# One branch around a whole attention stage, held twice in the program, instead of a branch in every tile

## The edit

The further branches are gone. Each engine reads one count, the largest of all batches, and takes one of two versions of its whole loop over the tiles: `stage(True)`, with the further work in every tile, or `stage(False)`, with four chunks. The long version stands first in the program, so that an engine that takes the short one jumps over it. Three loads that need no count are issued by SyncE ahead of its branch, in the order they had. GpSimd's program is the same.

```diff
-            more_n = sbp("more_n", [1, NT], I32)
+            more_n = sbp("more_n", [1, 1], I32)
...
-            def further(eng, counts, j):
-                return eng.If(counts[j] > FEW)
-            def load_counts(eng):
+            def either(eng, stage):
                 eng.wait_ge(order_ready, 2)
-                return [eng.value_load(more_n[0:1, j:j + 1], min_val=0, max_val=NCH) for j in range(NT)]
+                n = eng.value_load(more_n[0:1, 0:1], min_val=0, max_val=NCH)
+                with eng.If(n > FEW):
+                    stage(True)
+                with eng.If(n <= FEW):
+                    stage(False)
...
                     load_sure(sp, 0, 0)
-                    for j in range(NT):
-                        if j == 1:
-                            counts = load_counts(sp)
-                        if j + 1 < NT:
-                            if j >= 1:
+                    load_sure(sp, 1, 0)
+                    load_sure(sp, 0, 1)
+                    def stage(full):
+                        for j in range(1, NT):
+                            if j + 1 < NT:
                                 sp.wait_ge(scores_done, HB * j)
-                            load_sure(sp, j + 1, 0)
-                        if j >= 2:
-                            sp.wait_ge(pv_done, j - 1)
-                        load_sure(sp, j, 1)
-                        if j:
-                            load_further(sp, counts, j - 1)
-                    sp.wait_ge(scores_done, HB * NT)
-                    sp.dma_start(wqkv_sb[:, :, 0:2 * D], w_qkv[:, :, 0:2 * D]).then_inc(ld_wq, 16)
-                    load_further(sp, counts, NT - 1)
+                                load_sure(sp, j + 1, 0)
+                            if j >= 2:
+                                sp.wait_ge(pv_done, j - 1)
+                            load_sure(sp, j, 1)
+                            if full:
+                                load_further(sp, j - 1)
+                        sp.wait_ge(scores_done, HB * NT)
+                        sp.dma_start(wqkv_sb[:, :, 0:2 * D], w_qkv[:, :, 0:2 * D]).then_inc(ld_wq, 16)
+                        if full:
+                            load_further(sp, NT - 1)
+                    either(sp, stage)
...
-                    nc.vector.tensor_reduce(more_n[:], bank[0:1, 4, BC:BC + B].rearrange("o (j h) -> o j h", h=HB),
+                    nc.vector.tensor_reduce(more_n[:], bank[0:1, 4, BC:BC + B],
                                             AX_X, ALU.max).then_inc(order_ready, 1)
...
                     turn_tiles(pe, 0, 2)
-                    counts = load_counts(pe)
                     pe.wait_ge(order_ready, 4)
                     pe.wait_ge(xT_ready, NT)
                     pe.wait_ge(selw_ready, 3)
...
-                    def further_scores(j):
-                        with further(pe, counts, j):
+                    def stage(full):
...
+                        scores(0)
+                        for j in range(NT):
+                            if full:
+                                further_scores(j)
+                            if j + 1 < NT:
+                                scores(j + 1)
+                            attend(j)
...
```

More of the change, by code:

```diff
@@ L310, in wait_chunks, with load_further @@
                 pe.wait_ge(ld_kept[part][j % 2], 16 * (FEW - SURE) * HB * (j // 2 + 1))
[L312 to L324, removed]
+            def load_further(sp, j):
+                for turn in range(2 * HB):
+                    if turn:
+                        sp.wait_ge(r_scores[j] if turn <= HB else r_pv[j], turn if turn <= HB else turn - HB)
+                    half = turn % HB
+                    for c in range(FEW, NCH):
+                        r = sp.value_load(order[0:1, (HB * j + half) * NCH + c:(HB * j + half) * NCH + c + 1],
+                                          min_val=0, max_val=BC - 1)
+                        sp.dma_start(crest[:, c - FEW], ctx_both[bass.ds(r, 1)].rearrange("a p n -> p (a n)")
+                                     ).then_inc(r_load[j], 16)
+                sp.wait_ge(r_pv[j], HB)
             with nc.Block() as block:
@@ L396, in _ @@
                     copy_turned(act, 0, 2)
-                    counts = load_counts(act)
                     act.wait_ge(zeroed, 2)
[L399 to L426, removed]
@@ L427, in _ @@
-                    norm_root(act, NT - 1, ATT)
-                    keep_values(act, NT - 2, 5)
+                    def stage(full):
+                        for j in range(NT):
+                            b = j % 2
+                            act.wait_ge(nmax_ready, j + 1)
+                            if j >= 2:
+                                act.wait_ge(pT_done, j - 1)
+                            nc.scalar.activation(prob[:, b], bank[:, b], ACT.Exp, bias=nmax[:, j:j + 1], scale=SC_CTX,
+                                                 accum_out=rsum[:, j, 0:1]).then_inc(exp_ready, 1)
+                            if j >= 2:
+                                keep_values(act, j - 2, 5)
+                            if full:
+                                nc.scalar.activation(prest[:], bank[:, 2:5].rearrange("p b n -> p (b n)")[:, 0:REST * P],
+                                                     ACT.Exp, bias=nmax[:, j:j + 1], scale=SC_CTX,
+                                                     accum_out=rsum[:, j, 1:2]).then_inc(r_exp[j], 1)
+                                for g in range(0, REST, 4):
+                                    n = min(4, REST - g)
+                                    act.wait_ge(r_pT[j], g // 4 + 1)
+                                    nc.scalar.activation(prestT[:, g:g + n],
+                                                         bank[:, 5, 0:n * P].rearrange("p (c q) -> p c q", c=n),
+                                                         ACT.Copy).then_inc(r_copied[j], 1)
+                            if j >= 1:
+                                norm_root(act, j - 1, ATT)
+                            act.wait_ge(pT_done, j + 1)
+                            if j >= 2:
+                                act.wait_ge(pv_done, j - 1)
+                            nc.scalar.activation(probT[:, b], bank[:, 5].rearrange("p (c q) -> p c q", c=FEW),
+                                                 ACT.Copy).then_inc(pT_copied, 1)
+                            if j >= 1:
+                                keep_turned(act, j - 1)
+                        norm_root(act, NT - 1, ATT)
+                        keep_values(act, NT - 2, 5)
@@ L430, in _ @@
+                    either(act, stage)
                 @block.vector
@@ L480, in _ @@
                                           .broadcast_to([BC, B, FEW, S])).then_inc(selw_ready, 1)
-                    counts = load_counts(vec)
                     vec.wait_ge(order_ready, 4)
[L484 to L520, removed]
-                        readout(j)
-                        norm_tile(vec, j, ATT, ATT_STD, NT)
+                    def stage(full):
+                        def maxima(j):
+                            b = j % 2
+                            vec.wait_ge(scores_done, HB * (j + 1))
+                            nc.vector.tensor_reduce(rmax[:, j, 0:1], bank[:, b], AX_X, ALU.max).then_inc(max_ready, 1)
+                            vec.wait_ge(max_ready, j + 1)
+                            if full:
+                                vec.wait_ge(r_scores[j], HB)
+                                nc.vector.tensor_reduce(rmax[:, j, 1:2], bank[:, 2:5].rearrange("p b n -> p (b n)")[:, 0:REST * P],
+                                                        AX_X, ALU.max).then_inc(r_max[j], 1)
+                                vec.wait_ge(r_max[j], 1)
+                                nc.vector.tensor_tensor(rmax[:, j, 0:1], rmax[:, j, 0:1], rmax[:, j, 1:2], ALU.max
+                                                        ).then_inc(r_max[j], 1)
+                                vec.wait_ge(r_max[j], 2)
+                            nc.vector.tensor_scalar(nmax[:, j:j + 1], rmax[:, j, 0:1], -SC_CTX, None,
+                                                    ALU.mult).then_inc(nmax_ready, 1)
+                        def readout(j):
+                            vec.wait_ge(exp_ready, j + 1)
+                            if full:
+                                vec.wait_ge(r_exp[j], 1)
+                            nc.vector.tensor_reduce(rall[:, j:j + 1], rsum[:, j], AX_X, ALU.add).then_inc(gain_ready, 1)
+                            vec.wait_ge(gain_ready, 3 * j + 1)
+                            nc.vector.reciprocal(rinv[:, j:j + 1], rall[:, j:j + 1]).then_inc(gain_ready, 1)
+                            vec.wait_ge(gain_ready, 3 * j + 2)
+                            nc.vector.tensor_tensor(gain[:, j:j + 1], rinv[:, j:j + 1], anyv[:, j:j + 1],
+                                                    ALU.mult).then_inc(gain_ready, 1)
+                            vec.wait_ge(gain_ready, 3 * j + 3)
```

(170 more changed lines are left out.)

## What the kernel has to compute

```python
scores = jnp.einsum('bsd,bmd->bsm', layernorm(x), ctx) * 512 ** -0.5
scores = jnp.where(mask[:, None, :], scores, -1e30)
x = x + jnp.einsum('bsm,bmd->bsd', softmax(scores), ctx)   # 0 where a batch keeps no key
x = x + causal_attention(layernorm(x), w_qkv, w_out)        # 16 heads
x = x + moe(layernorm(x))                                   # 64 experts, 8 for each token
```

## The kernel as it stood

| | us |
|---|---|
| median of three runs (lowest, highest) | 414.38 (412.05, 418.42) |
| the profiled execution: time, span | 410.9, 409.2 |
| TensorE busy in the span | 363.7 |
| VectorE, ScalarE, GpSimd busy | 220.4, 183.0, 173.0 |

### One profiled run, no edit

How to read it: one execution, slowest core, us unless ns; L and a number is a source line. 1 busy time by engine, 2 the same in 40 slices (tenths; PEclk the granted TensorE clock), 3 DMA queues, 4 the chain that set the end, 5 groups by cost and what they waited for, 6 DMA issues and landing times.

```text
span 409.2 us, 9252 instructions
## 1 busy us (share of the span) xinstructions
PE 363.7 (89%) x2987; PEld 278.5 (68%) x2988; DVE 220.4 (54%) x597; ACT 183.0 (45%) x364; POOL 173.0 (42%) x191
## 2 busy tenths in 40 slices
PE   2367887889996996999999999999999999999966
PEld 2265452344555655489998898998999889999622
DVE  3503312203564365367997565666666566655575
ACT  9322235111532234445655555555655556767300
POOL 0877730020000001336866566565756656665300
PEclk9989999899996699899999999999999999999999
DMA  6897745079966411129899999999999973225796
GB/s 230 290 324 241 227 157 207 2 246 422 415 198 251 155 51 54 38 63 338 315 330 335 330 334 316 317 316 319 313 313 322 308 276 90 78 79 182 255 398 241
DMA packets 34990, 99.02 MB, mean 242 GB/s; under 512 B 9449, under 2 KB 9577, under 8 KB 34810
## 3 DMA queue, kind: packets, MB, share of 16 engines
q1 hardware_dynamic: 21978, 77.47, 53.6%
q0 software_dynamic: 12960, 20.89, 15.4%
HBM read 97.61 MB, written 17.01 MB: 280 GB/s over the span
## 4 chain that ended last, share of the span: by engine, by line
PE 32%; DMA 9%; issue 8%; POOL 8%; DVE 2%; ACT 1%; POOLq 0%; DVEq 0%; ACTq 0%
PE bank L1151 18%; PE bank L1158 6%; DMA gathered<-tokens,idx 6%; POOL rows L1120 4%; PE bank L1130 4%; POOL gathered L1115 3%; DMA places<-rows 2%; PE bank L1508 2%; PE bank L1104 2%; DMA rows<-eo,idx 2%; PE bank L1537 1%; DVE hid L1419 0%; ACT sil L1488 0%; DVE idx L1111 0%; DVE hid_hi L1422 0%
## 5 line engine op out<-in xcount | busy, mean ns | idle before, releaser
L1151 PE MATMUL bank<-slotT,places 128*128 128x112 f32 x1008 | 127.2, 279 | 1.1 <-ACT slotT L1498 0.5
L1151 PEld LDWEIGHTS bank<-slotT,places 128*128 128x128 f32 x1008 | 117.5, 192 | 2.2 <-issue 1.0
L1115 POOL DMA_INDIRECT gathered<-tokens,idx x65 | 65.1, 1002 | 64.2 <-DVE idx L1111 32.6
L1120 POOL DMA_INDIRECT rows<-eo,idx x65 | 67.7, 1042 | 27.4 <-issue 23.7
L1419 DVE TENSOR_TENSOR hid<-sil,bank 128x112 f32<-128x112 f32 x65 | 17.6, 271 | 65.5 <-ACT sil L1488 65.3
L1493 ACT ACTIVATE eo<-bank 112x512 f32<-112x512 f32 x65 | 38.8, 597 | 26.9 <-PE bank L1158 26.9
L1488 ACT ACTIVATE sil<-bank 128x112 f32<-128x112 f32 x65 | 17.1, 264 | 60.2 <-PE bank L1151 60.2
L1429 DVE TENSOR_TENSOR dn_lo<-places,dn_hi 128x512 fp32r<-128x512 f32 x63 | 43.2, 686 | 0.0
L1093 DVE TENSOR_TENSOR pick<-slot,posp 128x448 bf16<-128x448 bf16 x64 | 39.2, 614 | 0.9 <-DVE over_slot L1349 0.9
L1483 ACT ACTIVATE dn_hi<-places 128x512 fp32r<-128x512 f32 x63 | 39.7, 630 | 0.0
L1130 PEld LDWEIGHTS bank<-ident,gathered 112*128 112x128 f32 x260 | 29.9, 141 | 12.6 <-DMA gathered<-tokens,idx 4.6
(11 more groups left out here) (209 smaller groups left out, 498.8 us busy)
## 6 DMA issues: line engine op xcount, KB each, us to landing
places<-in_w_expert SPq DMA_DIRECT2D x63, 768.0 KB, 7.8
places<-rows SPq DMA_DIRECT2D x7, 1024.0 KB, 8.2
cbuf<-in_ctx_both SPq DMA_DIRECT2D x16, 256.0 KB, 3.3
places<-in_ctx_both SPq DMA_DIRECT2D x16, 256.0 KB, 3.3
places<-in_w_qkv SPq DMA_DIRECT2D x1, 2048.0 KB, 8.7
last<-in_w_expert SPq DMA_DIRECT2D x2, 768.0 KB, 5.1
gathered<-tokens,idx POOLq DMA_INDIRECT x65, 6.2
rows<-eo,idx POOLq DMA_INDIRECT x65, 6.9
```

What stands on the lines that cost most here:

```text
L1115: return nc.gpsimd.indirect_dma_start(gathered[0:slots, b], None, tokens, bass.IndirectOffsetOnAxis(ap=idx[0:slots, u, 0:1], axis=0), boun ...
L1120: return nc.gpsimd.indirect_dma_start(rows, bass.IndirectOffsetOnAxis(ap=idx[0:slots, u, 1:2], axis=0), eo[0:slots, b], None, bounds_check ...
L1151: ins = nc.tensor.matmul(bank[:, 2 + b, half * SL:(half + 1) * SL], gate_w(w, half, k), slotT[:, b, k], start=(k == 0), stop=(k == KD - 1))
```

## Forecast, written ahead of the run

The prediction took TensorE to bound the first stage: 4.94 us of idle time removed, less 0.5 us for GpSimd's gathers and 0.5 for hand-overs, about 4 us, takes 414.4 to 410.4 us, range 406 to 414.5.

## Timing with the edit

Slower: a run takes 1.0% more time than it did.

The changed kernel takes 418.31 us (median of 20 runs, 413.67 to 422.67) against 415.81 us for the kernel before (20 runs, 410.63 to 419.1). The ratio is 1.0102, 95% interval 1.0065 to 1.0140: one per cent slower, where one per cent faster was forecast. Ratios here leave disturbed runs out, so they can differ from the ratio of the medians beside them.

What follows compares the result with a forecast made beforehand.

Steps and rivals of the forecast that it cites:

- The longer jump is hidden in 3.81 us of waiting, if it costs what the first skip did: On TensorE ahead of the first scores: the added jump should be hidden while TensorE waits 3.81 us for the first gathered chunk.
- VectorE, ScalarE and SyncE have slack: At the added longer jump in the first stage: these three engines have slack too; no size was given.
- The removed idle time, 4.94 us, less 1 us, is gained, and the stages behind simply start earlier: TensorE's first stage: idle times of 2.38, 1.31 and 1.25 us at skipped branches go, bringing about 4 us.
- GpSimd's gathers take 0.5 us of it back: Third tile's scores: gathers of its columns don't get faster, so scores can't start before about 36.1 us; 0.5 us is lost.
- the first gap: TensorE's idle time of 2.38 us before the second tile's scores, read as code fetching after a jump and expected to go.
- Slower if the jump costs several times a short one and stalls ahead of the first scores: about 418 us: All engines stall ahead of the first scores, 4 us more than the hidden 3.8; slower by over 2% had chance 0.06.
- the old gaps: TensorE's idle times at skipped branches in the first stage, together 4.94 us, expected to go except for normal hand-overs.

## Looking back

### Why the prediction was wrong

**The main cause.** The kernel became one per cent slower (1.0102) because TensorE's only jump now stands in front of the first scores and takes 6.14 us there: the first scores start at 25.85 us instead of 21.26, and GpSimd, whose next gathers wait for them, stands idle for 5.17 us. The second block begins 3.1 us later. Moving TensorE's branch alone to an earlier idle time, with the jump no shorter, brought the first scores to 21.78 us and the kernel back to 0.9994 of the time before (interval 0.9941 to 1.0046). Delaying the first scores of the kernel before by 7.4 us, with its branches as they were, made it slower by 1.6% (four runs, interval 0.8 to 2.4%). So the delay is the cause, and the jump is the cause of the delay.

**"The longer jump is hidden in 3.81 us of waiting, if it costs what the first skip did."** This step failed, twice. The waiting was counted from the moment TensorE fell idle, but the branch is behind a wait and the read of the count: it starts at 19.3 us, and in the changed kernel's trace the last gather for the first scores had landed at 21.6 us, so 2.3 us could be hidden. And the cost was read from the idle time that the old skip left (2.38 us) instead of from the record of its branch (3.45 us). At 3.45 us the jump would have shown by some 1.2 us; it took 6.14 us.

Length is not what made it grow: taken at 9.3 us, where data kept the DMA engines 10% busy, the jump over the long version took 3.37 us, at the end of the stage 3.78 us, and at its place in the changed kernel, but with some chunk loads held back (60%), 4.34 us. The difference lies in the time until a 16 KB transfer of instructions begins: 3.80 us in the changed kernel, where the chunk loads kept the DMA engines full (102% of 16 engines by the queues' shares), 1.69 us with loads held back, 1.0 us in the two others. So the chunk loads have a part in it, as holding some back showed. That they are the whole reason was not shown: in the kernel before, the first skip's transfer began 0.88 us after its branch with the queues at 110%. "Runtime: NRT & Kernel Launch" of the Trainium skill, section "Instruction fetch mechanics", says that a taken branch to a target outside the two 16 KiB pages held forces a DMA fetch before execution goes on; the trace agrees, with a transfer of 16,384 bytes inside each of these four branches.

**"VectorE, ScalarE and SyncE have slack."** This held. ScalarE began its table load for the stage at 19.14 us, 0.5 us after its branch, and its first exponentials waited until 32.59 us; SyncE was past its branches at 28.8 us, and its next load had to wait for the first scores until 31.6 us.

**"The removed idle time, 4.94 us, less 1 us, is gained, and the stages behind simply start earlier."** The idle times went as foreseen, but no gain in time was shown to come of it. With the four-chunk version first the ratio is 0.9889, but it rests on four runs, and the medians, 414.14 and 413.69 us, agree. With no branch at all the kernel takes 1.0029 of the time before (interval 0.9988 to 1.0071). In its trace TensorE reaches the second tile's weighted sum sooner, waits there 2.44 us for GpSimd's gather and goes on at a lower granted clock, and the second block begins only 0.3 us earlier. With the branch moved ahead the second block did begin 2.75 us earlier in the trace, and the kernel still took 0.9994 of the time before; why the earlier start did not show there is open. With a third chunk buffer, so that the third tile's gathers need not wait for the first scores, and without a branch, the kernel takes 0.9840 of the time before, and the second block begins 4.8 us earlier than without a branch alone: 1.4 us of this are the second tile's sum that starts earlier, 3.4 us the higher clock in two sums.

**"GpSimd's gathers take 0.5 us of it back."** The mechanism was named, on the wrong gather and as a small term. It looked at the third tile's columns, with the start of their gathers fixed at 27.43 us. Their start is not fixed: they follow the end of the first scores, in the changed kernel at 32.44 us. And the second tile's rows stand behind them in GpSimd's order; these were what TensorE waited for, 3.57 us in the changed kernel. The term's own sum was off as well: it put the landing of 3.8 us behind the end of the issue, where the row counts from its start, so that the columns would be there at about 35.1 us and not 36.1; and 37.55 less the first gap of 2.38 is 35.2 us and not 35.9.

**"Slower if the jump costs several times a short one and stalls ahead of the first scores: about 418 us."** The kernel took 418.31 us, but the agreement of the numbers is luck. The case supposed a jump of 7.8 us, for its length, that stalls all engines, and nothing gained from the old gaps. The jump took 6.14 us, its length was not the reason, and of all engines it held up TensorE alone where it counted, by 4.6 us. What the forecast gave this case was 0.06, for slower by over 2%; and its range, 406 to 414.5, ended where the kernel before stood (414.38), so that it left a loss of one per cent no room.

**Left open.** It is not known why the jump waits 3.80 us for its transfer here and the first skip before 0.88 us, both with full queues, nor whether the granted clock follows the shorter wait. The third chunk buffer was not tried with the old branches in place, so how much of the gain of 1.6% needs the branches gone is open, and an exchange of GpSimd's order (the second tile's rows ahead of the third tile's columns) was not tried at all.

### What to carry to other kernels

Cost a branch by its own record on the sequencer, and by where it stands. Here a taken jump of 3.4 to 3.8 us cost nothing where the engine still had work queued or waited for something else, and one of 6.1 us cost one per cent directly ahead of the critical work, while the loads for that work filled the DMA engines. If two versions of a stage are kept, let the common one stand first, or branch early: both took the loss away here. Before counting removed idle time as gain, follow the next wait of the same engine: the supplier that the idle time had hidden, and the buffer that it waits for, can take the gain back, as the second tile's gathers did here.

### What was not expected of the hardware

- A taken jump on TensorE took 3.4 to 6.1 us over nearly the same distance; 1.35 to 1.45 us of it lie after the instruction transfer has ended, with data on the DMA engines or without. "Advanced Engine Details and Errata" of the Trainium skill, section "Control Flow Timing", gives about 108 ns for a compare-and-branch. With the four-chunk version first the trace has 93 ns on TensorE for the branch that is not taken, near that figure; it says nothing of a taken branch that waits for its code.
- On SyncE, ScalarE and VectorE the branch itself is recorded with 45 to 67 ns in the two kernels. On SyncE the wait is seen only as the gap behind it: in the changed kernel the branch starts at 23.33 us and the sequencer's next record at 28.80.
- Short skips are not always cheaper: before, jumps over one tile's further scores took 3.45, 2.59 and 4.76 us, and 0.41 us for the last tile.
